# Fp32 gather rows turned two tiles at a time, a stacked first layer, one register load for three bases, and a reordered opening in a two-layer graph kernel

## What was changed

- The Q table becomes one fp32 row of 64 per node instead of three bf16 parts; a gather lands two tiles side by side, and one fp32 product with an identity turns two tiles at once. The first layer's result is stacked: edges 0 to 255 of a batch on PSUM partitions 0 to 63, edges 256 to 511 on 64 to 127. `w2s` is loaded twice, and the second layer is two products over half the rows each. Its result now shares a PSUM bank with the third layer's, and waits for that one to be read.
- VectorE reads the three bases of a step by one load of registers, without the check at run time, and makes `ohS` in another place of its step.
- In the opening, the clearing of `C` is cut in pieces over GpSimd, ScalarE and VectorE, part of it behind the index tables' work; `sT` is cleared by a DMA; the first layer norm uses other instructions; the Q table is stored as soon as its products are read out of PSUM.

The code for data that does not fit the windows, changed in the same way, is left out here.

```diff
-        q_tab = dram("q_tab", (SCOLS, PARTS * HID), BF16)
+        q_tab = dram("q_tab", (SCOLS, HID), F32)
...
-        w2s = sb("w2s", [HID, HID2], F32)
+        w2s = sb("w2s", [2 * HID, HID2], F32)
...
+        ident = work[:, 7600 - P:7600]
...
-        gat = r.take(SLOTS * TILES * PARTS * HID // 2).bitcast(BF16).rearrange("p (s j k n) -> p s j k n", s=SLOTS, j=TILES, k=PARTS)
+        r = Region(work[:, 0:7600 - P])
+        gat = r.take(SLOTS * TILES * HID).rearrange("p (s c u n) -> p s c u n", s=SLOTS, c=2, u=2)
         relb = r.take(BATCH).bitcast(I16).rearrange("p (s n) -> p s n", s=2)[0:PROWS]
...
-        h1s = r.take(BATCH)[0:HID]
+        h1s = r.take(BATCH // 2)
...
+        EARLY = [0, 8800, 14600, 20400, T0 - 8000, T0]
+        LATE = T0 - 8000
...
-        H1, H2, H3, CP = banks[0:2], banks[2], banks[3], banks[6:8]
+        H1, H2, H3, CP = banks[0:2], psum[:, 2:4, 0:BATCH // 2], psum[:, 2, BATCH // 2:], banks[6:8]
...
-        PQ_DONE = FILLS.index(("pq", 6)) + 1
         SRC_DONE = FILLS.index(("src", 1)) + 1
+        PQ_AT = FILLS.index(("pq", 0))
...
+        def half_of(bank, h, k):
+            return bank.rearrange("p (b h f) -> p h b f", h=2, f=HID)[:, h, 0:k, :]
+        def residue(n):
+            return pqr[:, n % 2, 0:len(groups(n)) * HID].rearrange("p (b f) -> p b f", f=HID)
...
+                for lo, hi in ((0, 64), (64, full)):
+                    sp.dma_start(nat[lo:hi, 1, :], e[(P + lo) * BATCH:(P + hi) * BATCH].rearrange("(p e) -> p e", e=BATCH)).then_inc(s_edges, 16)
                 sp.dma_start(nat[full:full + 1, 1, 0:TAIL], e[EDGES - TAIL:EDGES].rearrange("(p e) -> p e", p=1)).then_inc(s_edges, 16)
...
-            def store_table(table, h, lo, hi, landed_at):
-                sp.dma_start(table[lo * P:hi * P, :].rearrange("(b p) c -> p b c", p=P),
-                             pq[:, h, lo:hi, :, :].rearrange("p b k f -> p b (k f)")).then_inc(landed_at, 16)
-            sp.wait_ge(s_pq1, 4)
-            sp.wait_ge(s_pq2, 4)
-            store_table(q_tab, 0, 0, 16, s_qtab)
-            sp.wait_ge(s_pq1, 7)
-            sp.wait_ge(s_pq2, 7)
-            store_table(q_tab, 0, 16, BLOCKS, s_qtab)
+            def store_table(table, rows, lo, hi, landed_at):
+                sp.dma_start(table[lo * P:hi * P, :].rearrange("(b p) c -> p b c", p=P), rows[:, lo:hi, :]).then_inc(landed_at, 16)
+            sp.wait_ge(s_evac, PQ_AT + 4)
+            store_table(q_tab, qf, 0, 16, s_qtab)
             sp.wait_ge(s_idxd, 16)
             load_indices(0, 0)
             load_indices(1, 1)
-            store_table(p_tab, 1, 0, 16, s_ptab)
-            store_table(p_tab, 1, 16, BLOCKS, s_ptab)
+            sp.wait_ge(s_evac, PQ_AT + 7)
+            store_table(q_tab, qf, 16, BLOCKS, s_qtab)
+            sp.wait_ge(s_clear0, 1)
+            sp.dma_start(sT[0:80, :], C[0:80, 0:2 * SCOLS].bitcast(F32)).then_inc(s_clears, 16)
+            sp.wait_ge(s_pq1, 7)
+            sp.wait_ge(s_pq2, 7)
+            prows = pp[:, :, :, :].rearrange("p b k f -> p b (k f)")
+            store_table(p_tab, prows, 0, 16, s_ptab)
+            store_table(p_tab, prows, 16, BLOCKS, s_ptab)
...
-                    tab[0:1, bass.ds(TABC * i + 4, 2)], (mybir.EngineType.SP,), min_val=0, max_val=NODES - 1)[1]
+                    tab[0:1, bass.ds(TABC * i + 4, 2)], (mybir.EngineType.SP,), min_val=0, max_val=NODES - 1,
+                    skip_runtime_bounds_check_because=CLAMPED)[1]
...
-            G.memset(C[:, 0:T0].bitcast(F32), 0.0).then_inc(s_clear0, 1)
-            g.wait_ge(s_evac, 7)
-            G.memset(sT[0:HID + 1, :], 0.0).then_inc(s_clear, 1)
-            g.wait_ge(s_evac, PQ_DONE)
-            G.memset(C[:, T0:T0 + 2 * SCOLS].bitcast(F32), 0.0).then_inc(s_clear, 1)
-            g.wait_ge(s_qtab, 32)
+            for n in range(2):
+                G.memset(C[:, EARLY[n]:EARLY[n + 1]].bitcast(F32), 0.0).then_inc(s_clear0, 1)
+            G.memset(C[:, EARLY[2]:EARLY[3]].bitcast(F32), 0.0).then_inc(s_clear0, 1)
+            g.wait_ge(s_keyN, 1)
+            step = (EARLY[4] - EARLY[3]) // 16 * 2
+            for n in range(8):
+                lo = EARLY[3] + n * step
+                G.memset(C[:, lo:(EARLY[4] if n == 7 else lo + step)].bitcast(F32), 0.0).then_inc(s_clear0, 1)
...
-                    G.indirect_dma_start(out=gat[:, q, j, :, :].rearrange("p k f -> p (k f)"), out_offset=None, in_=q_tab,
+                    G.indirect_dma_start(out=gat[:, q, j % 2, j // 2, :], out_offset=None, in_=q_tab,
                                          in_offset=bass.IndirectOffsetOnAxis(ap=idx[:, q, j:j + 1], axis=0)).then_inc(landed[q], 16)
...
-                                   (w2s[:, :], W2), (w3s[:, :], W3),
+                                   (w2s[0:HID, :], W2), (w2s[HID:2 * HID, :], W2), (w3s[:, :], W3),
...
+            act.wait_ge(s_clear0, 1)
+            for n in range(2):
+                A.activation(C[:, LATE + 4000 * n:LATE + 4000 * (n + 1)].bitcast(F32), C[:, 0:4000].bitcast(F32), ACT.Copy).then_inc(s_clear1, 1)
...
-                k = len(groups(n))
                 act.wait_ge(s_pqr, n + 1)
-                A.activation(part(n, 1), by_half(pqr[:, n % 2, :], k), ACT.Copy).then_inc(s_pq1, 1)
+                A.activation(part(n, 1), residue(n), ACT.Copy).then_inc(s_pq1, 1)
...
-                    A.activation(part(n, 0), by_half(bank, k), ACT.Copy).then_inc(s_evac, 1)
+                    A.activation(qf[:, 4 * n:4 * n + k, :], half_of(bank, 0, k), ACT.Copy)
+                    A.activation(part(n, 0), half_of(bank, 1, k), ACT.Copy).then_inc(s_evac, 1)
...
-                A.activation(h1s, H1[s][0:HID, :], ACT.Relu).then_inc(h1_out, 1)
+                A.activation(h1s, H1[s][:, 0:BATCH // 2], ACT.Relu).then_inc(h1_out, 1)
...
-                A.activation(h2s, H2, ACT.Relu, bias=b2c[:, 0:1]).then_inc(h2_out, 1)
+                A.activation(h2s.rearrange("p (u e) -> p u e", u=2), H2, ACT.Relu, bias=b2c[:, 0:1]).then_inc(h2_out, 1)
...
-            center(x_sb, xc, sq)
-            V.tensor_scalar(stats[:, 1, :], stats[:, 0, :], 1.0 / FEAT, EPS, ALU.mult, ALU.add).then_inc(s_var, 1)
-            dve.wait_ge(s_w, 16 * 12)
+            link(V.tensor_reduce(stats[:, 0, :], x_sb, AX.X, ALU.add))
+            link(V.scalar_tensor_tensor(out=xc, in0=wide(stats[:, 0, :]), scalar=-1.0 / FEAT, in1=x_sb, op0=ALU.mult, op1=ALU.add))
+            link(V.tensor_tensor(sq, xc, xc, ALU.mult))
+            link(V.tensor_reduce(stats[:, 0, :], sq, AX.X, ALU.add))
+            V.scalar_tensor_tensor(out=stats[:, 1, :], in0=stats[:, 0, :], scalar=1.0 / FEAT, in1=eps, op0=ALU.mult, op1=ALU.add).then_inc(s_var, 1)
+            dve.wait_ge(s_w, 16 * 13)
             V.tensor_tensor(wpq[0:FEAT, HID:2 * HID], wpq[0:FEAT, HID:2 * HID], w1b[:, :], ALU.subtract).then_inc(s_wpq, 1)
             dve.wait_ge(s_std, 1)
             link(V.reciprocal(stats[:, 3, :], stats[:, 2, :]))
-            link(V.tensor_tensor(hn, xc, stats[:, 3, :].unsqueeze(2).to_broadcast([P, BLOCKS, FEAT]), ALU.mult))
-            V.tensor_scalar(hn, hn, 0.0, None, ALU.max).then_inc(s_h, 1)
-            dve.wait_ge(s_edges, 96)
+            for lo, hi in ((0, 12), (12, BLOCKS)):
+                V.scalar_tensor_tensor(out=hn[:, lo:hi, :], in0=xc[:, lo:hi, :], scalar=0.0, in1=wide(stats[:, 3, lo:hi]),
+                                       op0=ALU.max, op1=ALU.mult).then_inc(s_h, 1)
+            dve.wait_ge(s_edges, 128)
             V.tensor_copy(srcf[:, :, :], sN).then_inc(s_idxN, 1)
...
-            link(V.tensor_copy(tabN[:, :, 2], bmn[:, :]))
+            link(V.tensor_copy(tabN[:, :, 7], bmn[:, :]))
...
-                V.tensor_tensor(by_half(pqr[:, n % 2, :], k), by_half(banks[f % 8], k), part(n, 0), ALU.subtract).then_inc(s_pqr, 1)
+                V.tensor_tensor(residue(n), half_of(banks[f % 8], 1, k), part(n, 0), ALU.subtract).then_inc(s_pqr, 1)
...
             dve.wait_ge(s_evac, PRE)
-            dve.wait_ge(s_gen, 32)
-            V.memset(C[:, T0 + 2 * SCOLS:T1].bitcast(F32), 0.0).then_inc(s_clear, 1)
             dve.wait_ge(s_qtab, 32)
...
-            def base_of_sums(i):
-                return dve.value_load(tab[0:1, bass.ds(TABC * i + 2, 1)], min_val=0, max_val=NODES - 1)
-            def bases_of_counts(i):
+            def node(v):
+                return nc.s_assert_within(v, 0, NODES - 1, skip_runtime_bounds_check_because=CLAMPED)
+            def load_bases(at, n):
                 return nc.values_load_multi_w_load_instructions(
-                    tab[0:1, bass.ds(TABC * i, 2)], (mybir.EngineType.DVE,), min_val=0, max_val=(NODES - 1) * HI)[1]
+                    tab[0:1, bass.ds(at, n)], (mybir.EngineType.DVE,), min_val=0, max_val=(NODES - 1) * HI,
+                    skip_runtime_bounds_check_because=CLAMPED)[1]
+            def bases_for(i):
+                if later(i, 2):
+                    sums, *counts = load_bases(TABC * (i - 1) - 1, 3)
+                    return (node(sums), *counts)
```

(92 more changed lines are left out.)

10 lines of the change are left out of this document (3 added, 7 removed).

## The computation

```python
h = relu(layernorm(x))                                   # x: 3125 x 32
msg = concat([h[dst], h[src] - h[dst]])                  # 100000 edges, sorted by dst
m = relu(relu(relu(msg @ W1 + b1) @ W2 + b2) @ W3 + b3) @ W4 + b4   # 64, 128, 64, 32 wide
x = x + segment_sum(m, dst) / max(count(dst), 1)
h = relu(layernorm(x))
out = h                                                  # then ten rounds of smoothing over the edges
for _ in range(10):
    out = 0.9 * segment_sum(w[:, None] * out[dst], src) + 0.1 * h   # w = rsqrt(deg[src] * deg[dst])
return x + out / gamma
```

## Baseline

| what | us |
|---|---|
| median of 3 runs (1440.16 to 1445.53) | 1445.02 |
| the profiled execution, its own time | 1447.25 |
| its span in the trace | 1445.3 |
| PE busy | 1305.7 (90%) |
| VectorE (DVE) busy | 1005.4 (70%) |
| GpSimd (POOL) busy | 819.8 (57%) |
| ScalarE (ACT) busy | 619.5 (43%) |
| GpSimd's share of the chain that ended last | 31% |
| "issue" in that chain | 16% |

### Profiler output for the unedited kernel

How to read it: one execution, slowest core, us unless ns; L and a number is a source line. 1 busy time by engine, 2 the same in 40 slices (tenths; PEclk the granted TensorE clock), 3 DMA queues, 4 the chain that set the end, 5 groups by cost and what they waited for, 6 DMA issues and landing times.

```text
span 1445.3 us, 47338 instructions
## 1 busy us (share of the span) xinstructions
PE 1305.7 (90%) x15085; PEld 948.3 (66%) x15085; DVE 1005.4 (70%) x2680; ACT 619.5 (43%) x1068; POOL 819.8 (57%) x810
## 2 busy tenths in 40 slices
PE   1599999999999999999999999999987899999998
PEld 0466555555555655555555655555556899999998
DVE  9877777777767776767777767777756846676564
ACT  1655555555555555555555555555543800000000
POOL 6477777777777777777777777777742200000000
PEclk9599999999999999999999999999987999999999
DMA  2433333233333333323333333333320000000000
GB/s 47 121 66 64 63 62 63 62 63 63 62 62 62 62 62 62 62 62 62 63 62 62 63 62 62 63 62 62 62 34 12 0 3 3 4 4 3 4 3 14
DMA packets 132230, 70.18 MB, mean 49 GB/s; under 512 B 99692, under 2 KB 118771, under 8 KB 132158
## 3 DMA queue, kind: packets, MB, share of 16 engines
q0 software_dynamic: 25088, 38.59, 13.7%
q1 hardware_dynamic: 106306, 29.99, 9.6%
q10 hardware_dynamic: 764, 0.50, 0.1%
HBM read 64.73 MB, written 4.27 MB: 48 GB/s over the span
## 4 chain that ended last, share of the span: by engine, by line
POOL 31%; PE 25%; issue 16%; DMA 14%; DVE 6%; SPq 6%; ACT 1%; POOLq 0%; DVEq 0%; ACTq 0%
POOL work L460 31%; PE psum L1276 19%; DMA work<-q_tab,idx 8%; DMA idx<-idx_d 6%; SPq L363 5%; PE psum L1128 3%; PE psum L1247 2%; DVE stats L658 1%; DVE work L931 1%; ACT C L624 0%; DMA sT<-in_x 0%; SPq L330 0%; PE psum L1258 0%; PE psum L1155 0%; DVE work L719 0%
## 5 line engine op out<-in xcount | busy, mean ns | idle before, releaser
L460 POOL DMA_INDIRECT work<-q_tab,idx x784 | 772.6, 986 | 245.1 <-issue 222.2
L581 ACT ACTIVATE work<-psum 128x500 bf16<-128x500 f32 x392 | 230.1, 587 | 144.6 <-DVE C L810 71.8
L1276 PE MATMUL psum<-sT,C 128*128 128x96 bf16 x6250 | 272.9, 208 | 11.3 <-DVE sT L1016 6.5
L1276 PEld LDWEIGHTS psum<-sT,C 128*128 128x128 bf16 x6250 | 272.2, 99 | 12.0 <-DVE sT L1016 6.8
L810 DVE TENSOR_TENSOR C<-work,C 128x500 bf16 x392 | 168.8, 431 | 142.9 <-issue 136.2
L794 DVE TENSOR_SCALAR work<-iota_c,key 128x500 bf16<-128x500 f16 x784 | 245.2, 375 | 0.0
L1178 PE MATMUL psum<-work 128*128 128x500 bf16 x784 | 239.7, 373 | 0.0
L1155 PE MATMUL psum<-work,w2s 64*128 64x512 f32 x392 | 221.9, 646 | 0.0
L1128 PE MATMUL psum<-identb,work 128*64 128x128 bf16 x2352 | 169.0, 222 | 55.4 <-DMA work<-q_tab,idx 52.2
L1128 PEld LDWEIGHTS psum<-identb,work 128*64 128x64 bf16 x2352 | 138.8, 110 | 104.4 <-DMA work<-q_tab,idx 104.2
L1169 PEld LDWEIGHTS psum<-work 128*65 128x65 f32 x1568 | 108.1, 139 | 149.2 <-issue 148.6
(11 more groups left out here) (149 smaller groups left out, 1001.5 us busy)
## 6 DMA issues: line engine op xcount, KB each, us to landing
work<-rel_d SPq DMA_DIRECT2D x196, 96.0 KB
work<-q_tab,idx POOLq DMA_INDIRECT x784
work<-p_tab SPq DMA_DIRECT2D x392, 12.0 KB
idx<-idx_d SPq DMA_DIRECT2D x196, 2.0 KB
q_tab<-work SPq DMA_DIRECT2D x1, 768.0 KB, 4.9
p_tab<-work SPq DMA_DIRECT2D x1, 768.0 KB, 6.0
q_tab<-work SPq DMA_DIRECT2D x1, 432.0 KB, 4.4
p_tab<-work SPq DMA_DIRECT2D x1, 432.0 KB, 7.3
```

What stands on the lines that cost most here:

```text
L460: G.indirect_dma_start(out=gat[:, q, j, :, :].rearrange("p k f -> p (k f)"), out_offset=None, in_=q_tab, in_offset=bass.IndirectOffsetOnAx ...
L581: A.activation(cst[:, u, :], CP[u][:, 0:PCOLS], ACT.Copy).then_inc(cst_made[u], 1)
L1276: last = T.matmul(banks[n][:, o:o + 3 * FEAT], C[:, b * PITCH + m * P:b * PITCH + (m + 1) * P], y3[tp][:, b, :, :].rearrange("p k f -> p ( ...
```

## On the chip

New time over old: 1.005, so close to no change.

| | us |
|---|---|
| before, median of 20 runs (1438.64 to 1450.7) | 1444.39 |
| after, median of 20 runs (1444.76 to 1458.06) | 1451.54 |
| ratio after / before | 1.005, 95% interval 1.0034 to 1.0065 |
| the profiled execution after, its own time and its span | 1450.17 and 1448.3 |

The account below looks back on a forecast made before the run. The prediction took GpSimd's gathers to bound the edge loop. From 1445 us it subtracted 18 for the opening and 20 for the loop, giving 1407 us, between 1385 and 1427, with chance 0.93 of faster.

Parts of the forecast that it names:

- Opening, predicted -18 us: Before the edge loop: removing a VectorE instruction's 18.28 us stall inside GpSimd's clear brings tables and first gather about 18 us earlier.
- the 39 us that were forecast: End of the opening: the first gather, at 56.65 us before, was to start near 39 us.
- Loop, predicted -20 us: Edge loop: faster consumers give back part of 46 us (1018 against 972 for all gathers) through earlier index loads; 20 taken.
- The forecast end of the gathers before, 1074 us: Edge loop before the change: gathers end near 56.65 + 772.6 busy + 245.1 idle = 1074 us.
- the faster TensorE side: Edge loop: Q turned by two fp32 products instead of twelve bf16, second layer's 646 ns products split; these engines don't set the pace.
- VectorE's dropped register load: VectorE's edge loop step: it drops a register load, on an engine said not to set the pace; no size given.
- Fewer bytes in a row do not shorten a gather: Edge loop gathers: their number stays, and fewer bytes should not shorten work that looks like a cost per row.
- The rest of the span, predicted unchanged: Outside opening and gathers: the remaining 371 us of the span are work that the change hardly touches.
- The strongest case for slower, 1502 us by the second layer's wait for the third layer's read: Edge loop: the 383 ns read on every batch's path adds 75 us, 1502 us in all; slower had chance 0.03.

## Review

### Why the prediction was wrong

**The main cause.** The gathers set the pace of the edge loop, and a gather that begins while VectorE works on SBUF operands stands still until that instruction ends, if it is still running 0.12 us after the gather's start. The new TensorE side (fp32 Q rows turned two tiles at a time, stacked layers) brings the node sums, which release VectorE's step, 2.94 us after the rows' turn instead of 3.37, the gain lying in the stacked second layer. The longest instruction of the step, the 692 ns that make the `ohL` one-hots, then starts 0.29 us ahead of a gather (median) and holds 136 gathers in 181 batches, against 96 in 184 before. The mean gather rose from 986 to 1008 ns. Of the 25.3 us by which the first gather starts earlier, the longer gathers after the loop's first batches took back 15.9. With the old rows and layers put back and the rest of the change kept, the mean gather was 974 ns and the time 0.9826 of before; with the rows and layers kept and `ohL` cut into four instructions, the time was 0.9917 of before instead of 1.005.

**Opening, predicted -18 us: right in cause and nearly in size.** The prediction read an 18.28 us stall of a tiny VectorE instruction inside GpSimd's 22.51 us clear. It is gone in the changed kernel and comes back, at 18.63 us, when the clear in one piece and the old layer norm are put back; the first gather then starts 17.5 us later. Whether the cut clear or the new instructions would have done alone was not separated. The first gather came at 31.33 us, earlier than the 39 us that were forecast: with the old clear back it came at 48.86 us, still 7.8 us earlier than before. About 3 of these 7.8 us are the sooner stored fp32 table, since with the old rows back it came at 34.39 us; what makes up the rest was not separated. Of the lead of 25.3 us, 16.6 were left at the 33rd gather: GpSimd ran through its first eight gathers and then waited 5.24 us, and later 1.74 us, for index columns that are loaded inside the loop.

**Loop, predicted -20 us: this step failed.** The prediction took the gap between 1018 us for all gathers and 784 undisturbed ones of 1.24 us, 46 us, for time that faster consumers would give back through earlier index loads. There were no waits for indices to give back: between 110 and 1060 us the pause between two gathers is never over 0.4 us and has the same mean before and after, 0.305 us. The row of the profile that names index loads as releaser of part of the idle time (22.9 us in 75 cases before) names this same pause of 0.30 us in the cases where an index load was the last event. Of the 46 us, 6.4 are the idle time ahead of the first gather, which lies outside the loop, about 3.5 come from rounding the pause to 0.30 us, and 35.7 are longer gathers, 986 ns against 940: time behind VectorE. So what was taken for time to win back was a wait that the change makes longer. From the first gather to the last the changed kernel needs 24.6 us more, not 20 less: 8.7 up to the 33rd gather and 15.9 after it, the latter all longer gathers. (The forecast end of the gathers before, 1074 us, has the same 6.4 us in it twice; they end at 1067.9.)

**What the faster TensorE side was worth: right as work, wrong as time.** Turning the rows took 0.71 us in a batch instead of 0.86, the second layer 0.70 instead of 1.12. TensorE spent what it saved waiting for gathered rows (172.2 us instead of 52.2). The prediction had said that these engines don't set the pace, and then gave them 20 us all the same.

**VectorE's dropped register load: named and not priced, but the new step is a gain.** Alone in the kernel before, the new step (one load of registers, and `ohS` made in another place; the two were not separated) gave 0.9901 of before: its mean gather is 969 ns, since `ohL` then starts 0.47 us after a gather's start and holds hardly any (1.1 us against 19.9). In the changed kernel it gave nothing that can be measured: with the old step put back there the time was 1.0023 of before, against 1.005, with the intervals overlapping.

**Fewer bytes in a row do not shorten a gather: right.** The shortest and the median gather are 940 and 947 ns with either row.

**The rest of the span, predicted unchanged: 3.7 us longer.** TensorE stops in the smoothing rounds where their loop goes back, three times: for 3.2, 2.8 and 3.3 us before, 4.0, 3.9 and 3.2 after. The changed kernel stops once more, for 2.1 us, in the last round. TensorE's idle time in front of their 6250 products is 11.3 to 11.9 us in the four traces with the old TensorE side and 14.4 to 16.0 us in the four with the new one. Their code is the same in all of them; why it stops longer there was not tried.

**The strongest case for slower, 1502 us by the second layer's wait for the third layer's read: did not come about.** All waits of the second layer for that read make up 13.6 us in the trace, on an engine that waits 172.2 us for gathered rows. The time did end on the slower side, by another way.

What stays open: the rows, their turn and the stacked layers were put back together, so that the stacked second layer alone does it is read from the traces (0.42 us sooner from its start to the node sums) and not shown by a run. `ohL` moves 0.75 us against the gathers, from 0.46 us behind one to 0.29 ahead, and only 0.42 of that is accounted for in this way.

### What to carry to other kernels

Where GpSimd's gathers set the pace, look at the spread of their durations before anything else: here a mean above the median was time lost behind VectorE, and it depended on where the long VectorE instructions fall in the period, so that making another engine faster cost time. Try cutting a long VectorE instruction into short ones (0.9917 of before here, against 1.005 uncut), or placing it just behind a gather's start (0.9901, with the new VectorE step alone in the kernel before), and look at a stretch in order of time after each change to the loop. An earlier start of a paced loop is kept in full only if the small loads that feed it come as early; here late index columns cost 6.7 of 25.3 us.

### What the runs showed of the hardware that was not expected

- A gather is held by a VectorE instruction that began ahead of it, while one that begins later in its 940 ns neither holds it nor runs longer for it. In the trace of the kernel before with the new VectorE step, a 0.69 us instruction ran from 565.49 us inside a gather that began at 565.02 and took 0.94. GpSimd's clear, in contrast, held a 25-element VectorE instruction for 18.28 us. The Trainium skill, on the page "SBUF — State Buffer", section "SBUF: two separate sides", says that the first of the two gets the pair "for the whole instruction"; for the clear the trace agrees, for a gather it does not.
- During such a clear, a reduction and the two-input form of the layer norm did not stand still (0.99 us each from 6.31 and 7.33 us, inside a clear from 3.41 to 9.6 us; a reduction of the same size outside a clear, in the kernel before, took 1.00 us): it was the one-input instruction of 128x25 fp32 that did.
- An instruction that had begun less than about 25 ns before the gather hardly ever held it (5 of some 1270 in the eight traces); between 25 and 60 ns some did and some did not. Counting those on SBUF operands that began more than 45 ns earlier and were still running 0.123 us after the gather's start gives each gather's duration to within 15 ns for 98% of the gathers between 110 and 1060 us before and over 99% after. In the kernel with the new VectorE step alone, counting from 60 ns on gives a mean wait of 12.7 ns against 23.8 measured; 29 gathers held to the end by instructions that began 24 to 58 ns ahead make up 8 ns of the difference.
- The smoothing loop's stops where it goes back (2.8 to 4.4 us in the eight traces) are the same in place and differ between kernels with the same loop. The Trainium skill, on the page "Runtime: NRT & Kernel Launch", section "Instruction fetch mechanics", says that a taken branch can force a fetch of instructions; no run here shows that this is the cause.
